# One graph block on one core: sort columns shared out 146 to 245, and expert outputs combined and normalised in groups of three tiles beside the second graph pass

## The edit

Two things are changed. The constant `SCAT` goes from 168 to 146, so POOL scatters 22 columns less, and 245 columns go by one-hots: 23 behind each of the node tiles 14 to 23, and 15 behind tile 24. And the loop that combined the expert rows is left out for the first mixture, as are `ln_second` and the statistics: in their place `combine_norm(k)` does all of it, from the combination to the normalised tiles, for a group of tiles. Group 0 is tiles 0 and 1, groups 1 to 7 have three tiles each, group 8 is tiles 23 and 24. Group 0 stands ahead of the second pass, group t+1 ahead of tile t's banks on DVE. ACT's square roots (`deviations`) stand ahead of its copies in the same way. The weights of the next layer start at tile 8. For the first mixture `yg` moves from `hst` to the last 2560 columns of `accb`.

```diff
-SCAT = 168
+SCAT = 146
...
-        yg = hst[:, :, :, :].rearrange("p z (a b) d -> p (z a) b d", b=2)
+        yg = [accb[:, 3840:6400].rearrange("p (s m d) -> p s m d", m=2, d=D),
+              hst[:, :, :, :].rearrange("p z (a b) d -> p (z a) b d", b=2)]
...
+            if ahead:
+                ahead(0)
             columns(0)
             for t in range(T):
+                if ahead:
+                    ahead(t + 1)
                 if t + 1 < T:
                     columns(t + 1)
                 hx_turn(act, n, t)
...
-            root(va)
-            hx_act(act, 1, (0, 2))
+            def deviations(k):
+                a, b = max(3 * k - 1, 0), min(3 * k + 2, T)
+                if a < b:
+                    act.wait_ge(s_sv, k + 1)
+                    ac.activation(va[:, a:b], va[:, a:b], ACT.Sqrt).then_inc(s_sr, 1)
+
+            hx_act(act, 1, (0, 2), ahead=deviations)
...
+            groups = [range(0, 2)] + [range(a, min(a + 3, T)) for a in range(2, T, 3)]
+
+            def combine_norm(k):
+
+                for t in groups[k]:
+                    dve.wait_ge(s_cg[t % U], 32 * (t // U + 1))
+                    v.scalar_tensor_tensor(x[:, t, :], yg[0][:, t % U, 0, :], pw[:, 0, t:t + 1], x[:, t, :], ALU.mult, ALU.add)\
+                        .then_inc(s_cm1, 1)
+                    dve.wait_ge(s_cm1, t + 1)
+                    v.scalar_tensor_tensor(x[:, t, :], yg[0][:, t % U, 1, :], pw[:, 1, t:t + 1], x[:, t, :], ALU.mult, ALU.add)\
+                        .then_inc(s_cmbd, 1)
+                for t in groups[k]:
+                    dve.wait_ge(s_cmbd, HEAD + t + 1)
+                    last = v.bn_stats(bst[:, t, :], x[:, t, :])
+                ch(last)
+                for t in groups[k]:
                     last = v.bn_aggr(mv[:, t, :], bst[:, t, :])
+                ch(last)
+                a, b = groups[k][0], groups[k][-1] + 1
+                v.tensor_scalar(va[:, a:b], mv[:, a:b, 1], 1.0, EPS, ALU.mult, ALU.add).then_inc(s_sv, 1)
+                dve.wait_ge(s_sr, k + 1)
+                ch(v.reciprocal(va[:, a:b], va[:, a:b]))
+                if b == T:
+                    ch(v.tensor_scalar(va[:, T - 1:T], va[:, T - 1:T], pone, None, ALU.mult))
+                for t in groups[k]:
+                    v.tensor_scalar(xn[:, t, :], x[:, t, :], mv[:, t, 0:1], va[:, t:t + 1], ALU.subtract, ALU.mult)\
+                        .then_inc(s_ln, 1)
...
             def ahead(t):
-                if t + 2 < T:
-                    normal(t + 2)
-                if t > 0:
+                if t + 1 < len(groups):
+                    combine_norm(t + 1)
+                else:
                     next(weights, None)
                     next(weights, None)
```

More of the change, by code:

```diff
@@ L248, in gps_block @@
         s_bn = sem("s_bn")
+        s_sv = sem("s_sv")
+        s_sr = sem("s_sr")
         s_sq = sem("s_sq")
@@ L354, in gps_block @@
         s_turn_sp = sem("s_turn_sp")
-        s_turn_dve = sem("s_turn_dve")
         s_dt = sem("s_dt")
@@ L423, in hx_turn, with hx_act @@
                 eng.wait_ge(s_hst[g % 2], 16 * (g // 2))
-        def hx_act(act, n, blocks, between=None, beside=None):
+        def hx_act(act, n, blocks, between=None, beside=None, ahead=None):
             def columns(t):
@@ L672, in body @@
                     for m in range(2):
-                        g.indirect_dma_start(yg[:, s, m, :], None, ys_d,
+                        g.indirect_dma_start(yg[n][:, s, m, :], None, ys_d,
                                              bass.IndirectOffsetOnAxis(mix[:, z, m, s:s + 1], axis=0))\
@@ L1483, in normalise @@
                     .then_inc(s_ln, 1)
[L1485 to L1491, removed]
         def moe_dve(dve, ch, n):
@@ L1630, in moe_dve @@
                 outputs(TURNS - 1, 1, z)
+            if n == 0:
+                return
             with dve.Fori(0, TI) as i:
@@ L1636, in moe_dve @@
                     xt = x[:, bass.ds(t, 1), :].rearrange("p a d -> p (a d)")
-                    v.scalar_tensor_tensor(xt, yg[:, s, 0, :], pw[:, 0, bass.ds(t, 1)], xt, ALU.mult, ALU.add)\
+                    v.scalar_tensor_tensor(xt, yg[n][:, s, 0, :], pw[:, 0, bass.ds(t, 1)], xt, ALU.mult, ALU.add)\
                         .then_inc(s_cm1, 1)
                     dve.wait_ge(s_cm1, n * T + t + 1)
-                    v.scalar_tensor_tensor(xt, yg[:, s, 1, :], pw[:, 1, bass.ds(t, 1)], xt, ALU.mult, ALU.add)\
+                    v.scalar_tensor_tensor(xt, yg[n][:, s, 1, :], pw[:, 1, bass.ds(t, 1)], xt, ALU.mult, ALU.add)\
                         .then_inc(s_cmbd, 1)
[L1642 to L1646, removed]
             dve.wait_ge(s_cmbd, HEAD + (n + 1) * T)
@@ L1959, in rsq @@
                 RS[0] += 1
-            def ln_second():
-                dve.wait_ge(s_bn, 2 * TI + 1)
-                for t in range(T):
-                    last = v.bn_aggr(mv[:, t, :], bst[:, t, :])
[L1966 to L1970, removed]
+            groups = [range(0, 2)] + [range(a, min(a + 3, T)) for a in range(2, T, 3)]
[12 more added lines that the diff above has]
+                for t in groups[k]:
+                    last = v.bn_aggr(mv[:, t, :], bst[:, t, :])
+                ch(last)
[8 more added lines that the diff above has]
+                        .then_inc(s_ln, 1)
             def ln_first():
@@ L2128, in _ @@
             moe_dve(dve, ch, 0)
[L2130 to L2136, removed]
+            combine_norm(0)
             weights = relation_weights(dve, ch, 1)
             def ahead(t):
-                if t + 2 < T:
-                    normal(t + 2)
-                if t > 0:
+                if t + 1 < len(groups):
+                    combine_norm(t + 1)
+                else:
                     next(weights, None)
```

## The computation

```python
xn = _layernorm(x, axis=-1)
x = x + _L0_gnn_ref(edge_index, xn, edge_type_8, ...) + _L0_mix_ref(xn[None], ...)[0]
x = x + _L0_ffn_ref(_layernorm(x, axis=-1)[None], ...)[0]     # the first mixture of experts
xn = _layernorm(x, axis=-1)                                   # the norm that is moved
x = x + _L1_gnn_ref(edge_index, edge_type_8, xn, ...) + _L1_mix_ref(xn[None], ...)[0]
x = x + _L1_ffn_ref(_layernorm(x, axis=-1)[None], ...)[0]     # the second mixture
...
combine = (jax.nn.one_hot(topk_idx, NUM_EXPERTS, dtype=x.dtype) * topk_w[..., None]).sum(axis=1)
...
out = jnp.einsum('ted,te->td', y, combine)                    # the combination of expert outputs
```

## Where the time went without the edit

| what | value |
|---|---|
| median of three runs | 3186.12 us (3184.17 to 3186.22) |
| the profiled execution, its own time | 3182.99 us |
| its span, from the first to the last instruction | 3181.2 us |
| mean granted TensorE clock | 0.884 |
| busy: PE, DVE, POOL, ACT | 2461.5, 1562.5, 1572.0, 769.3 us |

### Its profile

One profiled execution on the slowest core, in us unless ns is written; L12 is line 12 of the kernel. 1 busy time (PEld: TensorE's weight loads), 2 busy tenths in 40 slices (PEclk: granted clock), 3 DMA queues, 4 the chain that ended last, 5 costly groups with the idle time before them and its releaser, 6 DMA issues.

```text
span 3181.2 us, 40059 instructions
## 1 busy us (share of the span) xinstructions
PE 2461.5 (77%) x9556; PEld 1612.7 (51%) x9556; DVE 1562.5 (49%) x4810; ACT 769.3 (24%) x2273; POOL 1572.0 (49%) x1688
## 2 busy tenths in 40 slices
PE   7998488788715993699788888788888842999990
PEld 3343255455415782344455555455555521888880
DVE  6754456777632323442666766477766750111113
ACT  3598122233211221111011111111112211232320
POOL 1377777777742004100777777577777745000006
PEclk9999799788857997799899999899998965999995
DMA  6321233333344764233555555533333343665654
GB/s 218 153 92 68 60 106 106 99 104 106 103 109 152 226 215 140 93 132 150 178 180 173 181 184 183 130 106 105 106 103 106 106 88 126 203 208 202 218 172 124
DMA packets 220618, 446.68 MB, mean 140 GB/s; under 512 B 40078, under 2 KB 139768, under 8 KB 209944
## 3 DMA queue, kind: packets, MB, share of 16 engines
q1 hardware_dynamic: 145704, 255.00, 23.0%
q0 software_dynamic: 74736, 189.67, 21.4%
HBM read 326.60 MB, written 117.94 MB: 140 GB/s over the span
## 4 chain that ended last, share of the span: by engine, by line
PE 38%; DMA 8%; DVE 4%; issue 4%; POOL 4%; DVEq 1%; ACT 0%; SPq 0%; ACTq 0%; POOLq 0%
PE pb L697 8%; DMA Gf<-hx_d,gid 7%; PE pb L975 6%; PE pb L962 6%; PE pb L408 6%; PE pb L730 5%; POOL Gf L625 2%; PE pb L756 1%; PE pb L762 1%; POOL hst L673 1%; DVE xc L1093 1%; POOL xs_d L653 1%; PE pb L814 1%; DVE oh L1063 1%; PE pb L769 1%
## 5 line engine op out<-in xcount | busy, mean ns | idle before, releaser
L625 POOL DMA_INDIRECT Gf<-hx_d,gid x1245 | 1193.8, 959 | 632.5 <-issue 430.4
L697 PE MATMUL pb<-Gf,oh 128*128 128x256 f32 (+1 forms) x2490 | 812.4, 437 | 248.0 <-DMA Gf<-hx_d,gid 173.4
L697 PEld LDWEIGHTS pb<-Gf,oh 128*128 128x128 f32 x2490 | 463.1, 209 | 537.9 <-issue 245.4
L1093 DVE TENSOR_TENSOR xc<-xc,pb 128x264 f32 (+1 forms) x830 | 349.2, 421 | 313.0 <-PE pb L697 290.6
L408 PE MATMUL pb<-wcat,xT 128*128 128x512 f32 x900 | 376.8, 573 | 0.1
L665 POOL COPY mix<-pwi 128x5 int32 (+1 forms) x20 | 4.3, 247 | 667.1 <-DMA ys_d<-moe 667.0
L1063 DVE TENSOR_SCALAR oh<-iota,dstl,inv 128x128 f32<-128x128 f32 x830 | 298.5, 361 | 0.1
L1011 ACT ACTIVATE moe<-pb,parT 128x256 f32<-128x256 f32 (+1 forms) x384 | 170.3, 448 | 446.4 <-PE pb L962 441.0
L408 PEld LDWEIGHTS pb<-wcat,xT 128*128 128x128 f32 x900 | 168.7, 192 | 183.9 <-issue 181.5
L1093 DVE TENSOR_TENSOR accb<-accb,pb 128x256 f32 x415 | 173.1, 417 | 170.6 <-PE pb L697 161.2
L1797 POOL DMA_INDIRECT rec_d<-accb x168 | 167.8, 999 | 167.3 <-DVEq L2069 113.7
(11 more groups left out here) (342 smaller groups left out, 3167.0 us busy)
## 6 DMA issues: line engine op xcount, KB each, us to landing
hx_d<-hst SPq DMA_DIRECT2D x75, 1024.0 KB
tmpb<-in_L_ffn_W_dram SPq DMA_DIRECT2D x32, 1024.0 KB, 5.2
accb<-in_L_ffn_W_dram SPq DMA_DIRECT2D x32, 1024.0 KB, 5.4
Gf<-hx_d,gid POOLq DMA_INDIRECT x1245
tmpb<-in_L_ffn_W_dram SPq DMA_DIRECT2D x32, 512.0 KB, 3.9
accb<-in_L_ffn_W_dram SPq DMA_DIRECT2D x32, 512.0 KB, 4.4
moe<-dl_d SPq DMA_DIRECT2D x52, 256.0 KB, 3.6
ys_d<-moe SPq DMA_DIRECT2D x49, 256.0 KB, 2.2
```

The source lines that it names most:

```text
L625: nc.gpsimd.indirect_dma_start(G[:, q, 0:D], None, hx2_d if n == 2 else hx_d, bass.IndirectOffsetOnAxis(gid[:, c:c + 1], axis=0)).then_inc ...
L697: nc.tensor.matmul(pb[bank[c % len(bank)]][:, 0:width], oh[:, k % OHN, :], G[:, q, 0:width], start=True, stop=True).then_inc(s_sg, 1)
L1093: v.tensor_tensor(at, at, pb[bank[c % len(bank)]][:, 0:width], ALU.add).then_inc(s_acc, 1)
```

## Measured

The kernel now needs 2.8% less time.

The changed kernel took 3095.43 us (median of 4 executions, 3092.76 to 3097.63) against 3185.18 us (median of 4) of the kernel before beside it: a ratio of 0.9718, 95% interval 0.9701 to 0.9735. The profiled execution took 3095.63 us. The forecast was 3094 us, 1.4 us less. Of its terms the sort's gain was put 3 to 4 us too high, the start's gain 0.8 us too low and the groups' cost 2 us too high; these misses cancel in good part, so the total fits better than its terms.

A forecast was written before the change was run, and what follows sets the result against it. POOL's scatters set the first gather, and POOL's gathers bound the first mixture's end while PE idled; 3182.99 - 27.4 - 66.5 + 3 = 3092.1, plus half of 3.1 for the median, gives 3094 us; range 2 below 3088 to 3110.

The forecast's parts named there:

- the sort's gain: End of the sort: 22 scatters less on POOL let DVE's add and the first gather start 27.4 us earlier.
- the start's gain: Start of the second pass: only group 0 is combined ahead of it, so PE starts 66.5 us earlier.
- the groups' cost: Second pass: the groups beside PE's tiles are not quite hidden, costing 3 us, from nothing up to 6.4 or 8.
- The one-hots' side: Sort: 22 more one-hot columns at 0.58 us cost 12.8 us, so PE's last product ends at 321.7.
- the one on the last scatter: Sort's end: from last scatter to DVE's add 5.07 us stay, so POOL's side lets the add start at 321.37.
- released by PE or by the load within 1 us of each other: Sign in the sort: last scatter at about 316, add at about 322, both sides releasing it almost at once.
- less than DVE's period, so it isn't the bound: Second pass: POOL supplies three tiles in 8.25 us, less than DVE's 8.7, so POOL does not bound it.
- The gathers landing late: Rival, second pass: gathers behind store packets cost 1 us per group per us past 8.5; 3106 or 3122 us; chance 0.10.
- One of the prediction's own signs of being wrong: Second pass: the prediction is wrong if DVE's waits beside the groups name the gather's DMA.
- The low clock: Rival, second pass: PE throttled, 7.9 us more per tile; 3157 us for eight; chance 0.04, twelve or more 0.01.
- The dearer one-hots: Rival, sort: one-hots cost 0.78 us per column, the gain is 23.1 and the time 3098 us; chance 0.08.
- The gain not going through: Rival, first gather: POOL is held by something other than `gid`, the sort's gain is gone, 3121 us; chance 0.02.

The follow-up runs named there:

- changed, again: The changed kernel once more, unedited, beside the kernel before on another chip: 3096.41 us, ratio 0.9706.
- sort alone: The kernel before with SCAT 146 instead of 168, the combination staying ahead of the second pass: 3162.36 us, ratio 0.9915.
- load ahead, groups of two: The changed kernel with groups of two tiles and SP's load of the records ahead of tile 24's store: 3093.51 us, ratio 0.9712.
- the run of the combination alone: The changed kernel with SCAT back at 168, leaving only the combination in groups beside the second pass: 3121.74 us, ratio 0.9786.

## Afterwards

### Why the prediction was right, and where it missed

**The sort, 27.4 forecast.** The one-hots' side was sized right: PE's last product ends 198.35 us after the first scatter, 198.0 forecast, at 0.58 us per column. The step that failed is the one on the last scatter: "5.07 us passed, for landing and load; that stays." It didn't stay: 6.60 us passed. The prediction itself says that the stores of the first pass end 12 us later, and looks only at whether they are ahead of the gather; the last of them, tile 24's, moves from 305.0 to 318.2 us, onto the last scatter. So its sign "released by PE or by the load within 1 us of each other" failed too: they were 2.9 us apart. These rows tell it, in us after the first scatter of each trace:

| kernel | tile 24's store | last scatter | load | PE's last product ends | add |
|---|---|---|---|---|---|
| before | 181.4 | 220.4 | 222.5 | 185.2 | 225.5 |
| changed | 193.3 | 194.7 | 198.3 | 198.3 | 201.3 |
| changed, again | 193.3 | 193.5 | 198.1 | 198.3 | 201.2 |
| sort alone | 193.3 | 194.7 | 198.3 | 198.3 | 201.4 |
| 140 scattered | 193.3 | 186.6 | 193.6 | 201.8 | 201.9 |
| load ahead, groups of two | 196.7 | 193.9 | 196.2 | 198.3 | 199.9 |

The add gained 24.2 us, 225.5 to 201.3; 1.2 of that were lost again to chance, by the later first scatter, which makes the 23.0 at the first gather. Of the 3.2 us between 27.4 and 24.2, the store's place is worth 1.4, by the last run. The other 1.8 are there with the load ahead as well, for two reasons: the 146th scatter starts 193.5 to 194.8 us after the first in these runs, before 192.6, and the load, now beside the store, takes 3.7 us to the add in place of 3.0. The slower scatters aren't the sort's doing, as the run of the combination alone, with 168 columns, has its 146th at 194.0; their cause is open. In the changed kernel they cost little, as the load hangs on the store there.

Why a scatter behind the store is released late: its own data wait. In the changed kernel the last packet of the scatters starts 4.0 us after the store's issue, in the repeat as well, and the store's last packet ends 3.7 after it, whether the scatter left 0.24 or 1.38 us behind the store. Without a store the scatter's packets move 1.5 to 1.7 us after its start. That is what the prediction says of the gathers, that they stand behind packets of the store; it priced that for the gathers, where it was small, and not for the scatter. By the Trainium skill (DMA: Bandwidth & Descriptors, "Queues, rings and completion order") a transfer's completion count is also a strongly ordered write, which lands only after every earlier write of that DMA engine, across its queues. That can't be the main delay here, as the data themselves came late. It may have a part in the rest: from the scatter's last packet to the load 0.8 to 1.0 us pass behind a store and 0.4 without one. No run separates that.

**The start, 66.5 forecast, 67.3 measured**, 67.3 in the run of the combination alone too (78.16 to 10.81). From the second tile's second add to PE it takes 2.82 us, 3.2 forecast.

**The groups beside the pass, 3 forecast, 1.1 measured** (0.6 to 1.1 over the traces with groups of three). DVE's round was put at 8.7 us and is 7.36, as two groups of the changed kernel show, with no wait for a gather between their first adds:

```profile
1240.35 0.48 DVE L1967 SCALAR_TENSOR_TENSOR xc<-accb,pw,xc 128x256 f32<-128x256 f32 x1
...
1247.71 0.48 DVE L1967 SCALAR_TENSOR_TENSOR xc<-accb,pw,xc 128x256 f32<-128x256 f32 x1
```

The pairs of adds are dearer in the forecast: 0.65 + 0.48 us a tile; in the changed kernel the second add starts 0.52 us after the first and the next tile 0.40 after that. So DVE isn't the bound, with 0.6 us to spare, and what lateness there is comes from the gathers. Here a second step failed, "less than DVE's period, so it isn't the bound", on POOL's supply of 8.25 us. POOL issued the gathers of 24 tiles from 1201.32 to 1266.95, 2.73 us a tile or 8.2 for a group of three: more than DVE's 7.36, and 0.25 more than PE's 7.95. POOL is the slowest of the three, by so little that its head start covers nearly all of it. So the small cost was forecast about right for another reason than the one that holds. The difference of 1.1 is no clean price either, as PE's first tile took 11.37 us before and 10.4 to 11.5 in these traces.

**The gathers landing late** happened, one or two tiles in each execution with groups of three, at a price of 0.4 to 1.4 us each. One of the prediction's own signs of being wrong came true with it: DVE's waits beside the pass name the gather's DMA, 1.52, 0.77 and 2.50 us, each for the third tile of a group. The rival put the point from which it costs at 8.5 us; a way of 5.1 from issue to use was enough, since POOL, with no time in hand, sent the gather out only 2.6 us before it was wanted (1262.94; DVE stood from 1268.00 - 2.50 = 1265.50). It wasn't the outcome in size, and with groups of two, where POOL has time in hand, it was gone.

**The low clock** did not come: 1.00 over 67 us. The runs that starve PE show how far off it was. With the statistics four times PE was busy for 68.67 of 80 us, at 0.96. With groups of five it was busy for 39.75 of 52 us, at 0.87: in each of four rounds the granted clock fell to 0.50, its lower level, behind a wait of PE of 3.6 to 4.3 us, and the tile took 9.6 to 9.7 us for 7.9. The Trainium skill (TensorE: Matmul & The Clock Gate, "HAM oscillation — how this bites in real kernels") says that a loop whose matmuls wait in every round can be throttled anew in every round; the trace with groups of five agrees, and with groups of three the changed kernel's one wait beside the groups, 0.71 us, left the clock at 1.00. The rival's price, 7.9 us a tile, was over four times what such a round cost.

**The dearer one-hots** fall by the runs with 140 and 124 columns: 0.58, not 0.78. **The gain not going through** falls too: the first gather waits for `gid` in every trace, and its 23.0 us stand at the mixture's end as 22.6.

Together: -23.0, +0.4, -67.3, +1.1 and +1.0 make -87.8, where the forecast's terms made -90.9. That the forecast met the time to 1.4 us is in part luck: the sort's miss of 4.4 us was made good by 0.8 at the start, 1.9 at the groups and the 1.5 added for the median. What held is the direction of both parts: POOL's scatters had set the first gather, and the combination fits beside the pass.

### What to carry to other kernels

Where an edit makes one chain shorter and another longer, list the transfers that move with the longer chain and look for those that now run at the moment at which the shorter one is waited for: here it was not a busy engine but a 1 MB store of the same tile loop that held back a 1 KB scatter. Work that is laid in groups beside a busy engine must fit, with all that stands behind it on its own queue and with what feeds it, into that engine's round; the group's size, not the work's sum, decides (2 tiles hidden, 3 nearly, 5 not). When the median can't tell 23 from 27 us, positions counted from a common event in the trace can: from the first scatter, the store, the load and the add of two executions of the changed kernel agree to 0.2 us (the last scatter doesn't, 194.7 and 193.5).

### What the runs showed of the hardware

- A 1 KB scatter by POOL moved only behind the whole of a 1 MB store that SP had issued just ahead of it: from its start to the dependent load 2.1 us passed with no store near (2.12, 2.11), 3.6 with the store 1.4 us ahead, 4.6 with it 0.24 us ahead.
- A gather of POOL's landed in 2.7 us at the median while it had the DMA engines to itself, in 3.2 (at most 5.0) beside SP's stores of a tile each 7.95 us.
- Executions differ in places that the edits do not touch. Two of the changed kernel took 352 and 357 us from the first gather's last start to PE's second pass. The second and third gather of edge rows took 1072.6 to 1077.4 us with 146 or 168 scattered columns, 1081.5 and 1083.7 in the two runs with fewer. The causes are open.
